# Masked row maxima in one VectorE operation, and token routing cut into smaller pieces with six gather buffers

## The edit

1. Attention. The bf16 mask matmul of the maximum chunks is gone. Where a chunk touches the diagonal, VectorE now does one `tensor_tensor_reduce`: it adds a bf16 mask from SBUF (`max_mask`, a window of one ramp) to the chunk in PSUM, writes it back to PSUM and takes the maximum. Other chunks are reduced as before. The mask matmuls of the scores proper stay.
2. Experts. The pieces of routing are shorter and spread over more steps: layer norm and scaling in two halves, `choose_groups` split, `sort` split in three, the combine weights and slot weights moved behind the row lists; the row lists of the next phase come at step 20 of 23 instead of 16. The copy of the tile's result out of PSUM (`result`) and three quarters of the squares move from VectorE to ScalarE. The 32 small matmuls of the row lists become 16 of twice the columns. There are six gather buffers instead of four.

```diff
-LN_AT, GATHER_AT, RMS_AT, X_AT = 4, 4, 8, 9
+LN_AT, GATHER_AT, RMS_AT, X_AT = 4, 4, 8, 10
...
-            nc.gpsimd.affine_select(out=mask_q[:], in_=mask_q[:], compare_op=ALU.is_ge, fill=-BIG, base=0,
-                                    pattern=[[-1, P + 2]], channel_multiplier=1)
+            nc.gpsimd.affine_select(out=max_mask[:], in_=max_mask[:], compare_op=ALU.is_ge, fill=-BIG, base=QB - 2,
+                                    pattern=[[-1, QB + P]], channel_multiplier=1)
...
-                    ma, mb = max(qt * P - 2, lo), hi
-                    masked = mb > ma
                     last = nc.tensor.matmul(bank[:, 0:hi - lo], Q1[0:MROW, slot, qt * P:(qt + 1) * P],
-                                            K[0:MROW, slot, lo:hi], start=True, stop=not masked)
-                    if masked:
-                        o = ma - (qt * P - 2)
-                        last = nc.tensor.matmul(bank[:, ma - lo:mb - lo], identb[:], mask_q[:, o:o + mb - ma],
-                                                start=False, stop=True)
+                                            K[0:MROW, slot, lo:hi], start=True, stop=True)
...
-                    nc.vector.tensor_reduce(mx[:, h, col:col + 1], bank[:, 0:width], X, ALU.max).then_inc(ring_free, 1)
+                    diag = qt * P - c * QB
+                    if width > diag - 2:
+                        nc.vector.tensor_tensor_reduce(bank[:, 0:width], bank[:, 0:width],
+                                                       max_mask[:, QB - diag:QB - diag + width], 1.0, -BIG, ALU.add,
+                                                       ALU.max, mx[:, h, col:col + 1]).then_inc(ring_free, 1)
+                    else:
+                        nc.vector.tensor_reduce(mx[:, h, col:col + 1], bank[:, 0:width], X, ALU.max).then_inc(ring_free, 1)
...
-    XB, SL = 4, 3
-    SLOTS_AT = X_AT + 7
+    XB, SL = 6, 3
+    SLOTS_AT = X_AT + 10
...
-                    for cols, flags in ((slice(0, NTILE), in_tile_t), (slice(NTILE, 2 * NTILE), in_tile_q)):
-                        for j in range(NS):
-                            last = nc.tensor.matmul(bank[:, cols], in_row[:, j, :], flags[:, j, :], start=(j == 0),
-                                                    stop=(j == NS - 1))
+                    for j in range(NS):
+                        last = nc.tensor.matmul(bank[:, 0:2 * NTILE], in_row[:, j, :], in_tile_tq[:, j, :],
+                                                start=(j == 0), stop=(j == NS - 1))
...
+            def squares(n, t):
+
+                act.wait_ge(gathered, 2 * (HT * (n - B) + t + 2))
+                act.wait_ge(misc_full, index[("slots", n - 1)] + 1)
+                rows = xnT[:].rearrange("p c q -> p (c q)").rearrange("p (t d) -> p t d", d=D)
+                for j in (t, t + 1):
+                    nc.scalar.activation(rows[:, j, :], z[:, (n % B) * HT + j, :], ACT.Square,
+                                         accum_out=mv[:, j, 1:2]).then_inc(squared, 1)
+
+            def result(n):
+                act.wait_ge(y_full, n + 1)
+                if n >= SL:
+                    act.wait_ge(y_out[n % SL], 16 * (n // SL))
+                nc.scalar.copy(yo[:, n % SL, :], yb[:]).then_inc(y_ready, 1)
...
+                    ph, i = divmod(n, NTILE)
+                    side(ph, i)
+                    if B <= ph + 1 < PH and 0 <= i - GATHER_AT - 1 < 3:
+                        squares(ph + 1, 2 * (i - GATHER_AT - 1))
+                if n >= 2:
+                    result(n - 2)
...
+            def rank_groups():
+
+                p = lg[:, :, 0:G]
...
+            def combine_weights():
+
+                pairs = lg[:, :, G:NE12].rearrange("p t (g m) -> p t g m", m=2)
...
+            def place_rows():
+
                 s.mark(eng.tensor_tensor(in_row, rows_iota[:].unsqueeze(1).to_broadcast([P, NS, P]),
                                          row_in[:].unsqueeze(2).to_broadcast([P, NS, P]), ALU.is_equal))
+
+            def place_tiles():
+
                 s.link(eng.tensor_tensor(in_tile, tiles_iota[:].unsqueeze(1).to_broadcast([P, NS, NTILE]),
                                          tile_of[:].unsqueeze(2).to_broadcast([P, NS, NTILE]), ALU.is_equal))
-                s.mark(eng.tensor_scalar(in_tile_q, in_tile, token_in[:, 0:1], None, ALU.mult))
-                s.link(eng.tensor_tensor(in_tile_t, in_tile, token_tile[:].unsqueeze(2).to_broadcast([P, NS, NTILE]),
+                s.mark(eng.tensor_scalar(in_tile_tq[:, :, NTILE:2 * NTILE], in_tile, token_in[:, 0:1], None, ALU.mult))
+                s.link(eng.tensor_tensor(in_tile_tq[:, :, 0:NTILE], in_tile, token_tile[:].unsqueeze(2).to_broadcast([P, NS, NTILE]),
                                          ALU.mult))
                 eng.sem_inc(flags_ready, 1)
...
-            def weights_and_table(n):
+            def slot_weights(n):
 
                 b = n % B
                 for w, flags in ((0, chosen), (1, last_one)):
                     s.link(eng.tensor_tensor(scratch[:], cw[:], flags[:], ALU.mult))
                     s.link(eng.tensor_reduce(wt[:, b, w, :].unsqueeze(2), scratch[:], X, ALU.add))
 
+            def expert_table(n):
+
+                b = n % B
...
-                if B <= n < PH and 0 <= i - GATHER_AT < 4:
-                    dve.wait_ge(gathered, 2 * HT * (n - B) + 4 * (i - GATHER_AT + 1))
-                    if i == GATHER_AT:
-                        dve.wait_ge(misc_full, index[("slots", n - 1)] + 1)
-                    squares(n, 2 * (i - GATHER_AT))
+                if B <= n < PH and i == GATHER_AT + 3:
+                    dve.wait_ge(gathered, 2 * HT * (n - B + 1))
+                    dve.wait_ge(misc_full, index[("slots", n - 1)] + 1)
+                    squares(n, HT - 2)
                 if n < PH and i == RMS_AT - 1:
                     dve.wait_ge(dve_steps, s.n)
+                    if n >= B:
+                        dve.wait_ge(squared, 3 * HT // 4 * (n - B + 1))
                     root(1, rms_var, (1.0 if n < B else 1.0 / D, RMS_EPS))
                 if n < PH and i == RMS_AT:
                     root_end(1, rms_std, n + 1)
@@ -2097,22 +2140,33 @@
                     else:
                         dve.wait_ge(xs_out[(n - 1) % B], 16 * ((n - 1) // B + 1))
                         dve.wait_ge(misc_full, index[("x", n - 1, 1, 1)] + 1)
-                    for t in range(DVE_SCALES if n else HT):
+                if n < PH and 0 <= i - RMS_AT < 2:
+                    for t in (range(0, 3), range(3, DVE_SCALES if n else HT))[i - RMS_AT]:
                         eng.scalar_tensor_tensor(xn[:, t, :], z[:, b * HT + t, :], sd[:, 1, t:t + 1], norm_w, ALU.mult,
                                                  ALU.mult).then_inc(xn_ready, 1)
                 if n < PH and i == X_AT + 2:
                     less_maximum(n)
+                if n < PH and i == X_AT + 3:
+                    choose_groups(n)
                 if n < PH and i == X_AT + 4:
-                    choose_groups(n)
+                    rank_groups()
                 if n < PH and i == X_AT + 5:
                     choose_experts(n)
                 if n < PH and i == X_AT + 6:
                     count(n)
-                if n < PH and i == X_AT + 6:
+                if n < PH and i == X_AT + 7:
                     sort(n)
+                if n < PH and i == X_AT + 8:
+                    place_rows()
+                if n < PH and i == X_AT + 9:
+                    place_tiles()
                 if n < PH and i == SLOTS_AT:
-                    weights_and_table(n)
+                    expert_table(n)
                     rows_of_slots(n)
+                if n < PH and i == SLOTS_AT + 1:
+                    combine_weights()
+                if n < PH and i == SLOTS_AT + 2:
+                    slot_weights(n)
...
-            def result(n):
-                dve.wait_ge(y_full, n + 1)
-                if n >= SL:
-                    dve.wait_ge(y_out[n % SL], 16 * (n // SL))
-                eng.tensor_copy(yo[:, n % SL, :], yb[:]).then_inc(y_ready, 1)
 
```

More of the change, by code:

```diff
@@ L154, in build @@
             identb = sb2("identb", [P, P], BF16)
-            mask_q = sb2("mask_q", [P, P + 2], BF16)
+            max_mask = sb2("max_mask", [P, QB + P], BF16)
             mask_k = sb2("mask_k", [P, P + 2], BF16)
@@ L161, in build @@
             K = sb2("K", [MROW + 1, 2 * GH, T], F32R)
-            consts = (identb, mask_q, mask_k, first_neg, sumsel)
+            consts = (identb, max_mask, mask_k, first_neg, sumsel)
             block1(nc, sem, ident, ones, vkeep, const_ready, vkeep_in, qT, kT, vaug, vaug_t, kerP,
@@ L184, in block1 @@
            consts, khi, klo, K, ks_d, kern_d, vrow_d, x, ctxT, hist_W, ctx_W1, kg_W1, kg_W2, Wq, Wk, Wv, vecs, mask, mask_flag):
-    identb, mask_q, mask_k, first_neg, sumsel = consts
+    identb, max_mask, mask_k, first_neg, sumsel = consts
     with ExitStack() as ctx:
@@ L314, in _ @@
             nc.gpsimd.tensor_copy(identb[:], ident[:])
```

(53 more changed lines are left out.)

## The program it belongs to

```python
# attention: x is (2, 1024, 256)
attn = jnp.einsum('bhqd,bhkd->bhqk', q, k) * scale
attn0 = jnp.where(mask, 0.0, attn)                    # mask: key after query
attn = conv3x3(attn0, kernels)                        # one 3x3 kernel per batch and head
attn = jnp.where(mask, -jnp.inf, attn)
p = jax.nn.softmax(attn, axis=-1)
out = jnp.einsum('bhqk,bhkd->bhqd', p, v)
x = x + out @ proj_W + proj_b

# experts, on the layer-normed x
for _ in range(2):
    xf = rmsnorm(z, norm_w)
    macro = softmax(xf @ w_macro.T)                   # 4 groups, the best 2 are taken
    micro = softmax(einsum('td,ged->tge', xf, w_micro))   # 2 experts in a group, the better one
    combine = ...                                     # weight of each taken expert, [tokens, 8]
    h = silu(einsum('td,efd->tef', xf, w1))
    y = einsum('tef,edf->ted', h, w2)
    z = z + einsum('ted,te->td', y, combine)
x = x + z
```

## Where the time went without the edit

| | us |
|---|---|
| median of 3 runs | 1156.84 |
| profiled execution, its own time | 1155.64 |
| its span | 1153.9 |
| PE busy over the span (81%) | 932.0 |
| DVE busy (59%) | 676.3 |
| ACT busy (33%) | 383.6 |
| POOL busy (35%) | 408.0 |
| the row maxima on DVE (L1099), 356 of them, 552 ns in the mean | 186.0 |

### Its profile

One profiled execution on the slowest core, in us unless ns is written; L12 is line 12 of the kernel. 1 busy time (PEld: TensorE's weight loads), 2 busy tenths in 40 slices (PEclk: granted clock), 3 DMA queues, 4 the chain that ended last, 5 costly groups with the idle time before them and its releaser, 6 DMA issues. The chain is left out here.

```text
span 1153.9 us, 17505 instructions
## 1 busy us (share of the span) xinstructions
PE 932.0 (81%) x5672; PEld 681.4 (59%) x5672; DVE 676.3 (59%) x1506; ACT 383.6 (33%) x623; POOL 408.0 (35%) x421
## 2 busy tenths in 40 slices
PE   4768098989999999999996047897979797979992
PEld 2554075556555656565564036786868686868892
DVE  6841775656594848484601954737483648465644
ACT  0424101243434333434453233432333233423330
POOL 5110724260246051501002604433553354436541
PEclk8879555699999988899997557988998898989996
DMA  7151270245466354626105621221232133213523
GB/s 255 52 131 37 101 184 10 98 136 123 105 175 160 79 138 138 171 68 155 42 25 214 238 73 42 87 79 42 87 116 82 47 110 117 95 42 111 183 69 128
DMA packets 84797, 125.39 MB, mean 109 GB/s; under 512 B 26467, under 2 KB 56934, under 8 KB 84582
## 3 DMA queue, kind: packets, MB, share of 16 engines
q1 hardware_dynamic: 75494, 99.96, 29.7%
q0 software_dynamic: 8832, 24.13, 6.3%
q10 hardware_dynamic: 384, 0.13, 0.0%
HBM read 82.62 MB, written 41.44 MB: 108 GB/s over the span
## 5 line engine op out<-in xcount | busy, mean ns | idle before, releaser
L1099 DVE TENSOR_REDUCE mx<-ring 128x1 f32<-128x512 f32 (+2 forms) x356 | 186.0, 552 | 114.8 <-PE ring L966 82.7
L898 ACT ACTIVATE Pt<-spair 128x1024 f32<-128x1024 f32 (+1 forms) x192 | 154.8, 811 | 259.8 <-PE spair L1005 198.8
L962 PE MATMUL ring<-K,Q 96*128 96x512 f32 (+2 forms) x356 | 148.7, 443 | 40.1 <-DMA Q<-q_parts_scratch 34.6
L1612 POOL DMA_INDIRECT y_tokens<-yo,y_row x92 | 97.9, 1064 | 207.6 <-DVE yo L2134 198.1
L1000 PE MATMUL spair<-Q,K 97*128 97x512 f32 (+3 forms) x384 | 164.9, 429 | 6.7 <-issue 3.9
L1819 ACT ACTIVATE h<-hb 128x512 f32<-128x512 f32 x92 | 55.0, 598 | 261.1 <-PE hb L1721 261.1
L1001 PE MATMUL spair<-Q,K 96*128 96x512 f32 (+3 forms) x384 | 140.9, 367 | 0.0
L962 PEld LDWEIGHTS ring<-K,Q 96*128 96x128 f32 x356 | 75.4, 219 | 79.1 <-DMA Q<-q_parts_scratch 32.8
L1604 POOL DMA_INDIRECT xd<-x_tokens,x_row x92 | 100.3, 1090 | 54.5 <-issue 26.7
L2127 DVE TENSOR_TENSOR xTlo<-xb,xThi 128x256 fp32r<-128x256 f32 x92 | 38.9, 423 | 122.8 <-ACT xThi L1831 121.2
L1000 PEld LDWEIGHTS spair<-Q,K 97*128 97x128 f32 x384 | 82.2, 214 | 30.9 <-ACT Pt L898 14.7
(11 more groups left out here) (324 smaller groups left out, 1741.0 us busy)
## 6 DMA issues: line engine op xcount, KB each, us to landing
K<-k_parts_scratch SPq DMA_DIRECT2D x64, 192.0 KB, 5.4
Q<-q_parts_scratch SPq DMA_DIRECT2D x64, 192.0 KB, 5.9
Q<-q_parts_scratch SPq DMA_DIRECT2D x128, 96.0 KB, 2.9
yg<-y_tokens SPq DMA_DIRECT2D x32, 256.0 KB, 3.2
q_parts_scratch<-qhi SPq DMA_DIRECT2D x8, 768.0 KB, 3.8
q_parts_scratch<-qlo SPq DMA_DIRECT2D x8, 768.0 KB, 4.3
w1lo<-in_w1T SPq DMA_DIRECT2D x8, 512.0 KB, 9.5
w2lo<-in_w2T SPq DMA_DIRECT2D x8, 512.0 KB, 9.9
```

The lines of the kernel that those rows point to most:

```text
L898: nc.scalar.activation(Pt[:, n % 2, 2 * pair:2 * pair + 2, off:QB], spair[pair][:, :, off:QB], ACT.Exp).then_inc(p_ready, 1)
L962: last = nc.tensor.matmul(bank[:, 0:hi - lo], Q1[0:MROW, slot, qt * P:(qt + 1) * P], K[0:MROW, slot, lo:hi], start=True, stop=not masked)
L1099: nc.vector.tensor_reduce(mx[:, h, col:col + 1], bank[:, 0:width], X, ALU.max).then_inc(ring_free, 1)
L1612: pool.indirect_dma_start(ys_d[ph % B], at, yo[:, n % SL, :], None, bounds_check=2 * T + NTILE * P - 1).then_inc(y_out[n % SL], 16)
```

## Forecast, written ahead of the run

The prediction took TensorE to bound both attention and experts. It summed 28 us (attention), 33 (expert idle time), 10 (clock) and 4 (first routing, small matmuls) to 75 us less, 1082 us, range 1055 to 1112.

## On the chip

New time over old: 0.9489, so faster.

The changed kernel took 1089.15 us (median of 4 runs, 1078.52 to 1094.08) against 1156.82 us (4 runs, 1155.99 to 1160.27): a ratio of 0.9489, interval 0.942 to 0.9557, so 5.1% faster. The profiled execution took 1094.08 us, its span 1092.3 us.

What follows compares the result with a forecast made beforehand.

Steps and rivals of the forecast that it cites:

- TensorE is the limit in both stages: Attention and routed expert phases: TensorE bounds both, busy for 402.57 of 420 us and 310.19 of 360 us.
- 28 us from 252 mask matmuls at 0.11 us each: Attention: dropping 9 mask matmuls per head, 252 in the seven TensorE-limited groups, at about 0.11 us each, saves 28 us.
- The masked maximum costs VectorE no more than a tenth: Attention: the new VectorE operation is at most a tenth dearer than the reduction of 687 ns.
- the forecast of a slower kernel: Attention: masked maximum at three times 552 ns makes VectorE the limit; kernel about 1270 us; chance of slower 0.04.
- 33 us of idle time back: Routed expert phases: of roughly 50 us of TensorE idle time 33 come back; some waits remain at the scaled rows.
- 10 us of clock: Expert phases: fewer breaks in TensorE's work give back some granted clock, worth 10 us.
- The first term: Experts: the 33 us of idle time, mostly waits for row lists (30.7 us) and low part of x (23.4 us).
- The second term: Experts: the 10 us from a higher granted clock after fewer breaks.
- 4 us from the first routing and smaller matmuls: First routing and row lists: weights moved out of the first routing and halved small matmuls give 4 us.
- Three steps are enough for the first gathers: Experts: the later row lists leave three steps for the first gathers, which should be enough.

## Review

### Why the prediction was right, and where a step of it failed

The forecast was 1082 us (1055 to 1112) and the kernel took 1089.15 us. The total held, in part by luck, because one term was much too large and another too small: by the two traces the attention gave 8.6 us where 28 were forecast, and the experts with the first routing gave 54 where 47 were. Measured once more on a second chip, the same change gave 46 us (ratio 0.96) of the 75 forecast.

- **TensorE is the limit in both stages.** Right. In the attention it was busy for 410.51 of 428 us before and for 402.31 of 419 after. With the experts part alone the kernel took 1103.37 us against 1146.86 on that chip (ratio 0.9612), and TensorE's idle time in the phases with routing, 48.7 us in the kernel before, was 14.6 us in the changed kernel.
- **Attention: 28 us from 252 mask matmuls at 0.11 us each.** The step that failed. The work was sized nearly right: a masked chunk took 0.09 us less without its matmul, and length times granted clock of the stage went from 427.4 x 0.91 = 389 to 418.8 x 0.87 = 364 us of full clock, 25 less. That it would come off the time was wrong, because it took the clock as given. The stage got 8.6 us shorter, and the attention part alone made the kernel 0.7% faster (ratio 0.9875 to 0.998), about 8 us, or 2.7 us by the medians of all its 11 and the other's 14 runs. In four traces with the mask matmuls the attention's clock was 0.91, 0.91, 0.92 and 0.94; in five without them 0.87, 0.86, 0.83, 0.88 and 0.86. Their stages took 422.5 us in the mean with them (427.4, 425.5, 422.5, 414.5) and 422.7 without (418.8, 419.3, 438.3, 414.6, 422.7). Length times clock is 387 to 390 us in all of the first and 361 to 365 in all of the second: the work is less by nearly the amount that was forecast, and the lower clock takes most of it back, in the mean of these traces all of it.
- **The masked maximum costs VectorE no more than a tenth.** Right: 701 ns against 688 at 512 columns, and its second instruction overlaps the next. (The VectorE load that the forecast of a slower kernel started from was 248 us of the 420 by the trace, not 265, which makes that way no likelier.) With the plain reduction and no mask matmuls the clock stayed low (0.88); with the mask matmuls put back under the new operation it was 0.92. So the feared way to a slower kernel, a much dearer VectorE operation, did not occur, and the operation is not what lowers the clock.
- **Experts: 33 us of idle time back, and 10 us of clock.** The first term was right in size (34.1 us), but not in what it is made of: the forecast took most of it from the waits for the row lists and for the low part of x (xTlo, which VectorE splits off a tile's rows) and left some at the scaled rows. In the expert stage the waits for the scaled rows went altogether (7.2 us, three), as did those for the row lists (20.4 us, three), while those for the low part of x fell only from 23.4 to 18.5 us. The second term was mis-sized. The stage got 56.0 us shorter; besides the idle time TensorE's busy time fell by 21.6 us (380.85 to 359.24) for tiles of the same number, as the clock rose from 0.92 to 0.99 (about 2 us of it at most are the halved small matmuls: 32 took 1.01 us, 16 take 0.56, four times). Before, each wait for the row lists was followed by matmuls at half clock, four of them in 1.22 us instead of 0.72.
- **Which piece of the experts part does it.** The prediction named shorter pieces and the moved copy together. The copy is the smaller piece: with it moved alone the expert stage took 422.6 us, about 9 less than before, and the waits for the row lists (19.1 us) and scaled rows (8.8 us) stayed; with everything but the copy moved it took 386.6, about 10.5 more than with it. So of 56 us 9 to 11 are the copy and some 45 the rest. With four buffers instead of six the stage was as short, so the rest is the split and later pieces, together with the squares moved to ScalarE (8 us of VectorE's work) and the halved matmuls (2 us at most). That the shorter pieces are the cause in it, and not the later steps at which TensorE takes their results, follows from no run: the two were always changed together.
- **4 us from the first routing and smaller matmuls.** Wrong for the first routing: it took 93.7 us instead of 91.9. The weights moved behind the row lists are off its path, but TensorE's first hidden matmul then waited 6.4 us for the low part of x, where it waited 2.65 before.
- **Three steps are enough for the first gathers.** Right, and with room: with four buffers instead of six the expert stage took 376.8 us, the same, and no tile after the first waited for its rows.

The main cause of the measured 68 us is the experts' part, whose stage went from 431.5 to 375.5 us. VectorE's routing is cut and spread over more steps, so its results are there when TensorE takes them and the tile's operands no longer stand behind an 8.4 us chain: the 27.6 us of waits for row lists and scaled rows went to none. In all that is 34 us less idle time, and about 20 us less busy time at the higher clock. The Trainium skill, "TensorE: Matmul & The Clock Gate", Part 1, says that the array's clock is throttled by default and that activity releases it; the trace agrees for the experts, where the 20 us around a standstill of 6.81 us (780 to 800 us) had a clock of 0.76 before, and the same 20 us of the changed kernel, without one, had 1.00. In the attention it does not hold as simply: from 200 to 220 us of the kernel before TensorE was busy for 20.00 of 20 us at a clock of 0.50, so being busy did not release the clock there.

### What to carry to other kernels

When an engine serves both a pipeline and side work, look at the longest stretch in which it does nothing for the pipeline and at the step where the side work's result is taken, not at its busy share: VectorE was busy for 59% of the span before and after, and its longest such stretches (8.4 us) went to 4.2 us while the results were taken some steps later. Both together were worth most of the 56 us; which of them counts for more is not shown. The time of a TensorE-bound stage is its work at full clock divided by the granted clock, so read the clock of the stage again after a change: 25 us of saved matmul work came out as 8.6 us in one pair of traces and as none between the means of nine traces. A buffer count raised along with a change is to be tried alone, since here it did nothing.

### What the runs showed of the hardware that was not expected

- Leaving out 252 short bf16 matmuls (0.11 us each) from a stage in which TensorE was busy for 96% of the time, before and after, lowered its granted clock: 0.91 to 0.94 in four traces with them, 0.83 to 0.88 in five without. With the attention's part alone changed, the clock over the whole span was 0.842 in the median of 11 runs, against 0.863 in 14 runs of the kernel before. The drops are stretches at 0.50, some longer than 10 us, amid stretches at 1.00, in both kinds of kernel and not at the same places in each execution. TensorE is not short of work in them. Here is 200 to 220 us of the kernel before, then 310 to 330 us of the kernel after, in the form of the stage windows above:

```profile
200.00:220.00 20.00, 20.00 (x82) 11.57 (x80) 8.61 (x16) 6.39 (x8) 8.28 (x7) 0.50 0.10 39
310.00:330.00 20.00, 20.00 (x82) 12.55 (x80) 13.39 (x38) 6.19 (x8) 12.15 (x10) 0.50 0.45 112
```

  With the mask matmuls put back under the new operation there is one of 30 us (470 to 500) in which TensorE was busy for all 30.00 us at 0.50. Why the clock falls and stays low is left open. TensorE's idle time in the stage does not tell the two apart: 17.5 us before, 16.7 after. The Trainium skill, "TensorE: Matmul & The Clock Gate", section "A second HAM failure mode: psum-queue depth-cycling", tells of a kernel in which "the PE micro-idles between MM groups frequently enough that HAM oscillates", where HAM is that page's name for the monitor behind the clock gate; that may be how such a stretch begins here, but no run shows it, and inside the stretches above there is no idle time. An experiment with other short matmuls in their place was not made.
- The spread of one kernel's runs comes with the clock as well: the changed kernel ran from 1078.52 us at a mean clock of 0.870 to 1094.08 at 0.856, where the kernel before lay within 4.3 us in that comparison. It is not the changed kernel's alone: on a second chip 14 runs of the kernel before went from 1135.98 us at 0.870 to 1168.89 at 0.850.
- A `tensor_tensor_reduce` that writes its sum to PSUM and its maximum to SBUF is two instructions on VectorE, of 701 and 140 ns at 512 columns, and the next one starts 0.60 to 0.62 us after the first, so that the second costs next to nothing.
